# Moving the final eviction ahead of the last normalisation, with other places for statistics, other ring sizes and another order of transposes, in a macaron transformer block on eight cores

### What does this kernel compute?

```python
def _L0_attn_ref(x, Wq, bq, Wk, bk, Wv, bv, Wo, bo):      # 16 heads of 64
    Q = (x @ Wq.T + bq).reshape(B, N, H, Hd).transpose(0, 2, 1, 3)
    K = (x @ Wk.T + bk).reshape(B, N, H, Hd).transpose(0, 2, 1, 3)
    V = (x @ Wv.T + bv).reshape(B, N, H, Hd).transpose(0, 2, 1, 3)
    Q = _phi(Q)                
    K = _phi(K)
    KV = jnp.einsum('bhnd,bhne->bhde', K, V)
    out = jnp.einsum('bhnd,bhde->bhne', Q, KV)
    Z = K.sum(axis=2)
    norm = jnp.einsum('bhnd,bhd->bhn', Q, Z)[..., None] + EPS
    out = out / norm
    out = out.transpose(0, 2, 1, 3).reshape(B, N, D)
    return out @ Wo.T + bo

def _L0_ffn_ref(x, weight):
    return jnp.einsum('bsi,oi->bso', x, jnp.sign(weight))

# x: 32 x 2048 x 1024 float32
x = x + 0.5 * _L0_ffn_ref(_layernorm(x, axis=-1), L0_ffn_weight)
x = x + _L0_attn_ref(_layernorm(x, axis=-1), ...)
x = x + 0.5 * _L0_ffn_ref(_layernorm(x, axis=-1), L0_ffn_weight)
```

### What was edited?

The final eviction (`yt` from pC, `vY3`) of tile o moves from the head of the next slot to the tail of the same slot, between the third layer norm's statistics and u2, and the loop has one slot less. On VectorE the statistics of x move from the slot's end to behind `ek`; u0 goes between the two halves of phiQ, and the addition of the bias `bob` to `yt` goes behind the second `attnfm`. On ScalarE the reciprocal root for x moves ahead of the two exponentials of Q. The x ring has 5 tiles instead of 4 (a fifth is loaded ahead), the y ring 4 instead of 5. On SyncE the order in a slot becomes: transpose of u1, transpose of u0, load of x, store of the output, transpose of u2.

```diff
-NX = 4
-NY = 5
+NX = 5
+NY = 4
...
-        SLOTS = range(-LX, NT + LO + 1)
+        SLOTS = range(-LX, NT + LO)
...
             load_x(3)
+            load_x(4)
             for i in SLOTS:
-                o = i - 1 - LO
-                if 0 <= o < NT:
-                    e.wait_ge(vY3, o + 1)
-                    e.dma_start(out=tok(out, o), in_=yt[:, o % NY, :]).then_inc(dOut[o % NY], 16)
                 f = i + LF
...
-                t = i - LA
-                if 0 <= t < NT:
-                    e.wait_ge(vU2, t + 1)
-                    if t >= 2:
-                        e.wait_ge(tF2, t - 1)
-                    e.dma_start(out=u2fm[:, t % 2, :, :], in_=u2[:, :],
-                                transpose=True).then_inc(dU2T[t % 2], 16)
                 a = i + LX
...
                     load_x(a + 1)
+                o = i - LO
+                if 0 <= o < NT:
+                    e.wait_ge(vY3, o + 1)
+                    e.dma_start(out=tok(out, o), in_=yt[:, o % NY, :]).then_inc(dOut[o % NY], 16)
+                t = i - LA
+                if 0 <= t < NT:
+                    e.wait_ge(vU2, t + 1)
+                    if t >= 2:
+                        e.wait_ge(tF2, t - 1)
+                    e.dma_start(out=u2fm[:, t % 2, :, :], in_=u2[:, :],
+                                transpose=True).then_inc(dU2T[t % 2], 16)
...
+        def phi_q(v, q, k):
+            c = 2 * (q % 4) + k
+            v.wait_ge(sEQ, 2 * q + k + 1)
+            vsync(v, v.tensor_scalar(eq[:, k, :], eq[:, k, :], 1.0, None, ALU.min))
+            v.scalar_tensor_tensor(phiQ[:, (2 * q + k) % 4, :], pA[:, k, :], bq1[:, c:c + 1],
+                                   eq[:, k, :], ALU.add, ALU.max).then_inc(vQ, 1)
...
             for i in SLOTS:
-                o = i - 1 - LO
-                if 0 <= o < NT:
-                    v.wait_ge(tF2, o + 1)
-                    v.scalar_tensor_tensor(yt[:, o % NY, :], flat(pC), 0.5, yt[:, o % NY, :],
-                                           ALU.mult, ALU.add).then_inc(vY3, 1)
                 f = i + LF
...
                     v.tensor_tensor(ek[:, :], ek[:, :], kb[:, :], ALU.max).then_inc(vPhiK, 1)
-                t = i - LA
-                if 0 <= t < NT:
-                    v.wait_ge(dY1i[t % NY], 16 * (t // NY + 1))
-                    v.tensor_tensor(yt[:, t % NY, :], yt[:, t % NY, :], bob[:, :], ALU.add).then_inc(vYb, 1)
+                a = i + LX
+                if 0 <= a < NT:
+                    v.wait_ge(dX[a % NX], 16 * (a // NX + 1))
+                    bn_two(v, 0, xt[:, a % NX, :])
+                    if a >= 2:
+                        v.wait_ge(sR1, a - 1)
+                    aggr(v, 0, mv1[:, a % 2, :]).then_inc(vMv1, 1)
                 n = i - LN
...
-                    for k in range(2):
-                        c = 2 * (q % 4) + k
-                        v.wait_ge(sEQ, 2 * q + k + 1)
-                        vsync(v, v.tensor_scalar(eq[:, k, :], eq[:, k, :], 1.0, None, ALU.min))
-                        v.scalar_tensor_tensor(phiQ[:, (2 * q + k) % 4, :], pA[:, k, :], bq1[:, c:c + 1],
-                                               eq[:, k, :], ALU.add, ALU.max).then_inc(vQ, 1)
+                    phi_q(v, q, 0)
+                if 0 <= a < NT:
+                    v.wait_ge(sR1, a + 1)
+                    if a >= 2:
+                        v.wait_ge(dU0T[a % 2], 16 * (a // 2))
+                    v.tensor_scalar(u0[:, a % 2, :], xt[:, a % NX, :], mv1[:, a % 2, 0:1], rs1[:, a % 2, :],
+                                    ALU.subtract, ALU.mult).then_inc(vU0, 1)
+                if 0 <= q < NT:
+                    phi_q(v, q, 1)
                 if 0 <= n < NT:
                     v.wait_ge(sRd, 2 * n + 2)
                     v.tensor_tensor(attnfm[:, (n // 4) % 2, 2 * (n % 4) + 1, :], pC[:, 1, :], rd[:, 1, :],
                                     ALU.mult).then_inc(vAt, 1)
+                t = i - LA
                 if 0 <= t < NT:
+                    v.wait_ge(dY1i[t % NY], 16 * (t // NY + 1))
+                    v.tensor_tensor(yt[:, t % NY, :], yt[:, t % NY, :], bob[:, :], ALU.add).then_inc(vYb, 1)
                     v.wait_ge(tA, t + 1)
                     v.wait_ge(vYb, t + 1)
                     v.tensor_tensor(yt[:, t % NY, :], flat(pB), yt[:, t % NY, :], ALU.add).then_inc(vY2, 1)
...
                     aggr(v, 2, mv3[:, t % 2, :]).then_inc(vMv3, 1)
-                a = i + LX
-                if 0 <= a < NT:
-                    v.wait_ge(dX[a % NX], 16 * (a // NX + 1))
-                    bn_two(v, 0, xt[:, a % NX, :])
-                    if a >= 2:
-                        v.wait_ge(sR1, a - 1)
-                    aggr(v, 0, mv1[:, a % 2, :]).then_inc(vMv1, 1)
+                o = i - LO
+                if 0 <= o < NT:
+                    v.wait_ge(tF2, o + 1)
+                    v.scalar_tensor_tensor(yt[:, o % NY, :], flat(pC), 0.5, yt[:, o % NY, :],
+                                           ALU.mult, ALU.add).then_inc(vY3, 1)
                 if 0 <= t < NT:
                     v.wait_ge(sR3, t + 1)
...
                     v.tensor_scalar(u2[:, :], yt[:, t % NY, :], mv3[:, t % 2, 0:1], rs3[:, t % 2, :],
                                     ALU.subtract, ALU.mult).then_inc(vU2, 1)
-                if 0 <= a < NT:
-                    v.wait_ge(sR1, a + 1)
-                    if a >= 2:
-                        v.wait_ge(dU0T[a % 2], 16 * (a // 2))
-                    v.tensor_scalar(u0[:, a % 2, :], xt[:, a % NX, :], mv1[:, a % 2, 0:1], rs1[:, a % 2, :],
-                                    ALU.subtract, ALU.mult).then_inc(vU0, 1)
...
                     rden(e, pB[:, 0, :], rd[:, 0, :])
+                a = i + LX
+                if 2 <= a < NT:
+                    rstd1(a)
                 q = i - LQ
...
                     rstd(e, mv3[:, t % 2, 1:2], ln3[:, t % 2, :], rs3[:, t % 2, :], sR3)
-                a = i + LX
-                if 2 <= a < NT:
-                    rstd1(a)
```

### What does the profiler show before the change?

The page is one execution under the profiler, slowest core; times in us unless marked ns, Lnnn a source line. Parts: engine busy times, 40 slices in busy tenths (PEclk is TensorE's granted clock), DMA queues, the critical chain, the costliest instruction groups (busy, mean ns, idle before and its releaser), DMA issues.

```text
span 1609.4 us, 24563 instructions; the slowest of 8 cores (1597.5 to 1609.4 us)
## 1 busy us (share of the span) xinstructions
PE 1461.3 (91%) x7424; PEld 667.4 (41%) x7424; DVE 1113.9 (69%) x1750; ACT 490.4 (30%) x969; POOL 157.5 (10%) x289
## 2 busy tenths in 40 slices
PE   0598899899999999999999999999999987999987
PEld 0243344444444444444444444444444433444433
DVE  1475566768777777777777778777777746677765
ACT  2032222343233323323332332233223322333420
POOL 1011111010001000100100010101010100010000
PEclk9799999999999999999999999999999999999999
DMA  9877877455555554654555455556656522344334
GB/s 229 166 190 150 189 195 178 112 138 143 160 128 165 147 142 138 170 142 128 158 144 156 130 168 143 137 147 170 142 130 156 120 96 86 98 138 131 113 103 131
DMA packets 255934, 233.61 MB, mean 145 GB/s; under 512 B 209408, under 2 KB 209408, under 8 KB 255808
## 3 DMA queue, kind: packets, MB, share of 16 engines
q1 hardware_dynamic: 222336, 121.67, 33.3%
q0 software_dynamic: 33472, 110.38, 21.8%
HBM read 106.17 MB, written 83.89 MB: 118 GB/s over the span
## 4 chain that ended last, share of the span: by engine, by line
PE 56%; DVE 25%; issue 8%; DMA 7%; ACT 2%; SPq 1%; DVEq 1%; ACTq 0%
PE pB L446 25%; PE pC L446 12%; PE pA L530 11%; DVE st L247 5%; DVE yt L344 5%; DVE st L248 4%; DVE yt L259 4%; DMA u0fm<-u 4%; PE pA L446 4%; DMA xt<-x 2%; PE pKV L481 2%; DVE u L361 2%; SPq L183 1%; DVE yt L317 1%; DVE mv L251 1%
## 5 line engine op out<-in xcount | busy, mean ns | idle before, releaser
L374 ACT ACTIVATE ln<-mv,epsc 128x1 f32<-128x1 f32 x192 | 56.6, 295 | 814.9 <-DVE mv L251 814.9
L446 PE MATMUL pA<-sw,u0fm 128*128 128x512 bf16 x1008 | 238.6, 392 | 41.8 <-DMA u0fm<-u 30.3
L446 PE MATMUL pB<-wqo,attnfm 128*128 128x512 bf16 x1024 | 234.3, 382 | 7.4 <-DVE attnfm L323 7.3
L446 PE MATMUL pC<-sw,u2fm 128*128 128x512 bf16 x1024 | 234.3, 382 | 4.9 <-DVE yt L259 4.9
L446 PE MATMUL pB<-wk,u1fm 128*128 128x512 bf16 x1024 | 234.6, 383 | 0.0
L530 PE MATMUL pA<-u1q,wqo 128*128 128x512 bf16 x1024 | 234.0, 382 | 0.0
L446 PE MATMUL pC<-wv,u1fm 128*128 128x512 bf16 x1024 | 231.4, 379 | 1.3 <-DVE zacc L272 1.3
L446 PEld LDWEIGHTS pA<-sw,u0fm 128*128 128x128 bf16 x1008 | 100.2, 100 | 172.5 <-issue 63.5
L446 PEld LDWEIGHTS pB<-wqo,attnfm 128*128 128x128 bf16 x1024 | 99.6, 98 | 134.6 <-issue 19.8
L446 PEld LDWEIGHTS pC<-sw,u2fm 128*128 128x128 bf16 x1024 | 100.6, 98 | 128.6 <-issue 10.0
L530 PEld LDWEIGHTS pA<-u1q,wqo 128*128 128x128 bf16 x1024 | 100.9, 99 | 123.0 <-issue 3.9
(11 more groups left out here) (64 smaller groups left out, 1422.1 us busy)
## 6 DMA issues: line engine op xcount, KB each, us to landing
xt<-x SPq DMA_DIRECT2D x64, 512.0 KB, 4.7
y1scr<-xt POOLq DMA_DIRECT2D x64, 512.0 KB, 6.4
yt<-y1scr POOLq DMA_DIRECT2D x64, 512.0 KB, 4.3
out<-yt SPq DMA_DIRECT2D x64, 512.0 KB, 5.1
u1scr<-u1fm POOLq DMA_DIRECT2D x64, 256.0 KB, 2.3
u1q<-u1scr POOLq DMA_DIRECT2D x64, 256.0 KB, 3.7
wqo<-wfT SPq DMA_DIRECT2D x8, 512.0 KB, 11.4
wk<-wkT POOLq DMA_DIRECT2D x1, 2048.0 KB, 23.8
```

Of the source, the lines that this page charges most:

```text
L446: mm = e.matmul(dst, lhs(c), w_sb[:, c, h * 512:(h + 1) * 512], start=(c == 0), stop=(c == 7))
```

### What were the times without the change?

| | |
|---|---|
| time, median of 3 runs | 1612.5 us (1611.6 to 1761.11) |
| profiled execution: its own time, its span | 1610.93 us, 1609.4 us |
| TensorE (PE) busy | 1461.3 us, 91% of the span |
| VectorE (DVE) busy | 1113.9 us, 69% |
| ScalarE (ACT) busy | 490.4 us, 30% |
| mean granted TensorE clock of the slowest core | 0.980 of full |
| chain that ended last, by engine | PE 56%, DVE 25%, issue 8%, DMA 7% |

### What happened to the run time?

The edit saved 2.9% of the run time.

The changed kernel takes 1567.47 us (median; 1612.05 before), a ratio of 0.9708 with a 95% interval of 0.9663 to 0.9754. One execution in four of either kernel was in a slower state of the chip (1761.1 us before, 1674.0 after); medians count it, ratios use the others alone. On the page of after, TensorE's share of the chain that ended last has risen from 56% to 74%, and VectorE's has fallen from 25% to 8%.

The account below looks back on a forecast made before the run. In the full slots TensorE was taken to bound the kernel, busy 288 of 300 us. 1612.5 less 43 for the eviction's waits, plus about 2 for new small waits, gives 1571 us, range 1560 to 1594.

Parts of the forecast that it names:

- TensorE's wait for the final eviction: Full slots, before the key-value products overwrite pC: 43.3 us in 41 waits, forecast to go with the earlier eviction.
- Delays in the middle of the slot: x's statistics and u0 delay phiQ's second half and the second attnfm by a few tenths of a us, mostly hidden.
- the strongest way to a slower kernel: Late x tile or late VectorE middle stalls TensorE: 1.9 us in each of 41 slots, about 1647 us; slower: chance 0.02.
- The fifth tile of x: Fifth x tile loaded ahead: adds perhaps 3 us to the start and saves about as much later.
- all small waits: New small waits of TensorE, added to the total as about 2 us.

### Why was the prediction right, and which of its terms were not?

A slot is one turn of the pipeline's loop. F (into bank pA) and F2 (into pC) are the two feed-forward products, Q, K and A the projections for queries, keys and output; F comes right behind F2, and the key-value products right behind F. In the full slots, from the first F2 to the last K, all are at work; the filling slots lie ahead of them, the drain behind.

**The main cause, as predicted.** The prediction named TensorE's wait for the final eviction, 43.3 us in 41 waits, as what the change would remove, and it was. The eviction empties F2's bank for the key-value products, so it has to be over when TensorE ends F; before, VectorE did two tiles' statistics and two normalisations first and reached it 3.3 us after F2's end. With that eviction alone moved ahead of u2, and nothing else changed, the kernel took 1559.2 us (1613.4 for the kernel before in the same runs), and the wait fell to 5.9 us. With the whole change the full slots went from 940.7 to 898.6 us: 42.1 us, against the 43 that the prediction took from the rows. An ordinary full slot takes 22.23 us instead of 23.22; the last three slots of the stage, which have no F, gain 1.2 to 2.9 us each, in part because K ran at a lower clock there before (5.3 us at 0.68 of full, 3.6 us after). The time, 1567.5 us, lies near the 1571 forecast.

**Moving the eviction was not the only way, but the only full one.** With the eviction back at the head of the next slot but x's statistics and u0 moved away, the kernel still took 1582.1 us: ordinary full slots are as short as with the whole change, and only the slots without F and the drain give back some of the gain. What counts is whether VectorE's work between F2's end and the eviction lets the eviction end before F, not the eviction's number in the program. The gains of the two parts do not add.

**The drain was left out.** The prediction took nothing for the stage after the last K, and this stage gave 16.8 us: 9.1 up to the last Q, 7.7 behind it. It is VectorE that paced it before. The chain of waits of before, over one slot ahead of the last Q (start us, us, what):

```profile
1375.45 3.47 PE pB L446 x16
...
1379.08 1.24 DVE yt L344
...
1383.72 0.69 DVE yt L259
...
1384.85 0.56 DVE yt L317
...
1385.98 0.69 DVE attnfm L323
...
1387.02 3.63 PE pB L446 x16
```

and of after:

```profile
1361.25 3.45 PE pB L450 x16
1364.70 2.59 PE pC L450 x12
...
1368.59 3.45 PE pA L534 x16
...
1372.47 3.45 PE pB L450 x16
```

Before, each output projection waited for a ring through VectorE: the sum, the statistics, u2, the final eviction, the bias addition, then attnfm. That took 11.6 to 11.8 us from one projection to the next. After, the eviction fills the time in which VectorE waited for the reciprocal root, and the chain is TensorE's alone at 11.2 us. The wait table shows this badly: before, the 15 waits for attnfm sum to only 7.3 us. Behind the last Q, TensorE's products themselves were slower before. In the same chain (an A, an F2):

```profile
1552.38 6.56 PE pB L446 x16
...
1593.47 6.50 PE pC L446 x16
```

TensorE had waited 2.29 and 1.35 us shortly before this A and 3.46 us before this F2, both for VectorE, and its granted clock over either product was 0.55. Every core of before has one or two products of 4.9 to 6.6 us there; in after none has, and A and F2 take 3.6 us. With the eviction alone moved the drain was 13.5 us shorter. With only x's work put back to its old place it was 15.7 us shorter, so 2.2 of the other 3.3 us belong to the bias addition, the rings or SyncE's order; no run moved the bias addition alone.

**Delays in the middle of the slot are hidden only where there is something to hide behind.** The prediction said that x's statistics and u0, put ahead of phiQ (the evicted queries) and attnfm (the evicted attention), cost a few tenths that TensorE mostly does not see. In the full slots that is nearly so: they take 898.6 us with these moves and 896.8 without them. But between the first Q and the first output projection, A and F2 are not there yet, and F, which writes the bank that phiQ is read from, waits for phiQ directly. The first two such slots of after (timeline; PE, then DVE, then ACT):

```profile
288.33 1.01 PE L450 MATMUL pA<-sw,u0fm 128*128 128x512 bf16 x2 [6.65 <-DVE phiQ L258]
...
302.67 3.62 PE L534 MATMUL pA<-u1q,wqo 128*128 128x512 bf16 x16
...
310.83 5.03 PE L450 MATMUL pA<-sw,u0fm 128*128 128x512 bf16 x16 [4.12 <-DVE phiQ L258]
```

```profile
282.10 0.69 DVE L248 BATCH_NORM_STATS2 st<-xt 128x6 f32<-128x512 f32 x1 [3.12 <-DMA xt<-x]
...
306.08 0.21 DVE L252 BATCH_NORM_AGGREGATE mv<-st 128x2 f32<-128x12 f32 x1 [0.17 <-DVE st L249]
```

```profile
305.03 0.63 ACT L386 ACTIVATE rd<-rd 128x512 f32<-128x512 f32 x1
306.44 0.29 ACT L378 ACTIVATE ln<-mv,epsc 128x1 f32<-128x1 f32 x1 [0.79 <-DVE mv L252]
306.83 0.20 ACT L380 ACTIVATE rs<-ln 128x1 f32<-128x1 f32 x1
306.97 1.26 ACT L435 ACTIVATE eq<-pA,bqs 128x512 bf16<-128x512 f32 x2
```

In the first, x's tile was late by 3.12 us, and phiQ stood behind it in VectorE's queue; the prediction had named this, an x tile landing late, as the strongest way to a slower kernel, with 1.9 us in each of 41 slots; in this trace VectorE waits for x in filling slots alone, in none of the full ones. In the second, the first half of Q was done at about 304.4 (half of its 3.45 us), but its exponential began at 306.97. Until 305.66 ScalarE was at the reciprocal for the attention (L386); then it stood for 0.79 us at the reciprocal root for x, which waited for the statistics, and the exponential began behind that root, 1.3 us after 305.66. u0 then held up the second half of phiQ by another 0.7 us. Before, the same two waits of F were 2.55 and 2.00 us. With x's statistics, u0 and the reciprocal root put back to the end of the slot and the rest of the change kept, this stage took 94.1 us instead of 101.4 and the kernel 1559.6 us. The Trainium skill, "TensorE: Matmul & The Clock Gate" (section "Architectural detail: the array is 16× 32×32, not 1× 128×128"), says that ScalarE and VectorE work off their queues strictly in order; the 0.79 us for which ScalarE stood idle at the root, with a ready exponential behind it, agree with it.

**The fifth tile of x was to cost perhaps 3 us at the start and to save about as much later: the first was near, the second not seen.** The first K came 4.8 us later, and with the fifth load and ring place taken out of the change 3.5 us of it came back. TensorE's first wait, for the transposed first tile behind the queued loads, went from 38.4 to 42.2 us. Nothing was saved in the full slots: SyncE issues the load of a tile only behind the transpose of the tile before, so a longer ring does not load further ahead.

**So the forecast total was right by two errors that cancel**: the full slots -42.1 us (forecast -43), the drain -16.8 (forecast 0), the start and the filling slots +13.7 (forecast about +2 with all small waits, wherever they fall); together -45.2 us in the mean of the cores. That the time came so near to 1571 us is luck; that the eviction's wait was worth some 42 us is not.

### What carries over to other kernels?

Look for the product that waits and ask when its releasing eviction could have run; if the evicting engine has work with slack queued ahead of it, moving that one eviction was worth the whole wait here, and moving the slack work away was another way to most of the same gain, not to a further one. Price such a move in each stage of a pipeline, the filling and draining slots too: work that is hidden in a full slot may stand on the path where the products that hid it are missing. A longer ring loads further ahead in the steady state only if the place where loads are issued moves ahead too.

### What did the runs show of the hardware?

A wait of TensorE cost more than its own length where the granted clock fell with it. In the filling slots of after, F took 5.03 us behind a wait of 4.12 us for phiQ, instead of the 3.61 of a slot at full clock, and the mean granted clock in that stretch was 0.75 of full, between the levels of 1.2 and 2.4 GHz (last three columns: granted clock, DMA share, GB/s); in the slot before, behind the wait of 6.65 us, it was 0.62:

```profile
288.00:295.00 7.00, 6.45 (x32) 2.89 (x34) 0.71 (x2) 0.00 (x0) 0.00 (x0) 0.62 0.44 112
311.00:316.50 5.50, 5.49 (x32) 2.51 (x32) 0.80 (x2) 0.00 (x0) 0.00 (x0) 0.75 0.54 146
```

It fell before the change too: the two F behind the waits of 2.55 and 2.00 us took 5.30 us each (granted clock 0.72 in these stretches), and a third F of after, behind a wait of 2.12 us, took 5.30 us at 0.68. Counted to the start of the next product, F lost 3.4 us to the clock before and 5.5 after. With the waits for phiQ, 10.0 us before and 16.8 after, that makes 8.9 of the 9.0 us by which the stage from first Q to first A is longer in the core of the trace (7.5 in the mean of the cores).
